# Top-k cross-attention in periods with two units in flight, and half of its marks on GpSimd

## The chip, the cores and the metric

One core of one Trainium2 chip runs one program: two transformer layers over 2048 tokens of 256 channels. The metric is the device time of the program in microseconds, the median of the runs. Engines: PE (TensorE), ACT (ScalarE), DVE (VectorE), POOL (GpSimd) and SP (SyncE, which issues the transfers here).

## The reference, cut to what matters

The first layer is window self-attention, top-k cross-attention and a gated MLP, the second self-attention, masked cross-attention and an MLP. The change is in the top-k cross-attention: 16 heads of 16 channels, 2048 queries, 1601 context rows, and for each query only its 16 largest scores enter the softmax.

```python
def _topk_cross_attn(h, ctx, w_q, b_q, w_kv, b_kv, w_co, b_co):
    q = (h @ w_q + b_q).reshape(B, L, H, D)
    kv = (ctx @ w_kv + b_kv).reshape(B, Lc, 2, H, D)
    k, v = (kv[:, :, 0], kv[:, :, 1])
    scores = jnp.einsum('bqhd,bkhd->bhqk', q, k) / jnp.sqrt(jnp.float32(D)).astype(h.dtype)
    top_s, top_i = jax.lax.top_k(scores, TOPK)
    attn = jax.nn.softmax(top_s, axis=-1)
    vg = jnp.take_along_axis(v_bh[:, :, None, :, :], top_i[..., None], axis=3)
    o = jnp.einsum('bhqk,bhqkd->bqhd', attn, vg).reshape(B, L, C)
    return o @ w_co + b_co
```

## The kernel before

The stages of the program run one behind the other: setup, layer norm, projection, window attention, output projection, layer norm, projection, the top-k attention (from about 420 to 1883 us of the span), a check of its selection, output projection, MLP, and then the second layer, whose self- and cross-attention use the same function `attention` without `topk`.

The top-k attention works in units: one head `h` and one block `c` of 512 queries, 16 x 4 = 64 units. A unit has four rows (tiles) of 128 queries. Stage A: for each row PE makes the 128 x 1601 scores (`stage_a`, L794, four matmuls into four PSUM banks; there is one such set of banks, so a row waits for the copy of the row before). ACT copies them to SBUF (`copy`, L919). DVE selects (`select`): 20 MAX8 over 80 scores each give 160 candidates (`cand`, L1008), from which MAX8, MATCH_REPLACE8 and MAX8 give the 16th largest, the threshold (L1014, L1018, L1024). Then every score below the threshold is marked with 2^127: for rows 0 and 2 by DVE (L1050), for rows 1 and 3 by ACT (a steep Relu, `mark`, L927, with a threshold that DVE multiplies in L1048). DVE also splits the negated row maxima into three bf16 parts (`split_step`, L505 to L511); PE transposes them, ACT copies them out (`max_out`, L911) and SP sends them as three rows into `q_stack` (`max_rows`, L748).

Stage B: for each of 13 blocks of 128 context rows PE makes the transposed scores less their maxima (`stage_b`, L810) and subtracts the marks in four small matmuls (L814). The results alternate between two PSUM banks, so a block waits for the exponential two blocks back. ACT takes the exponentials (`prob`, L935, eight SBUF slots), PE multiplies them with the values (`values`, L828, four blocks side by side), ACT copies the sums out (`sums_out`, L941), PE transposes them (L839), DVE adds the four groups (L1082), inverts (L1090) and divides (L1095). DVE also counts how many candidates reach the threshold in each row (L1057) and keeps edges and thresholds; behind the stage `check_selection` finds units in which the candidates may have missed a score, and `redo_selection` computes such units again.

The order on each engine is written out by hand in `emit` of each block: while stage B of one unit runs, stage A and the selection of the next unit run beside it (`LEAD = 1`). On DVE two rows' scans follow one another, then the small instructions of the two rows, then the mark. Eight units are one turn of a hardware loop. Semaphores order the engines; GpSimd only copies the values of a head (`copy_v`, L768).

Of the kernel before, what the change touches and what calls it, by code (L numbers as in the profile page):

```python
# [19 lines left out]
BF16 = mybir.dt.bfloat16  # L20
U8 = mybir.dt.uint8
I32 = mybir.dt.int32
ALU = mybir.AluOpType
# [28 lines left out]
B_ROWS = STACK + 4  # L52
# [42 lines left out]
def build(nc, d):  # L95

    ctx = ExitStack()
    with ctx:
# [37 lines left out]
        mask_rows = sb("mask_rows", [1, 2, TOK], BF16)  # L136
# [5 lines left out]
        neg_max = sb("neg_max", [P, 2, NT])  # L142
# [11 lines left out]

        q_dram = nc.dram_tensor("q_rows", [C, STACK // D, TOK], BF16, kind="Internal").ap()
# [11 lines left out]
        cand = hT_flat[:, 2 * S_PAD:2 * S_PAD + QT * CANDS].rearrange("p (i n) -> p i n", i=QT)  # L167
# [3 lines left out]
        counts, edges, thrs = (w_qkv[:, 1, i * NQT:(i + 1) * NQT] for i in range(3))  # L171
        bad = w_qkv[:, 0, 0:NQT]
        bad2 = w_qkv[:, 0, NQT:2 * NQT]
        unit_bad = w_qkv[:, 0, 2 * NQT:2 * NQT + UNITS]
        up_to = work[0:UNITS, 0:UNITS]
        marks = scratch[:, 2 * S_PAD:6 * S_PAD].bitcast(BF16).rearrange("p (s n) -> p s n", s=2 * QT)
        probs = work[:, :].rearrange("p (s n) -> p s n", s=PT_SLOTS)
        hidden = work[:, :].rearrange("p (s n) -> p s n", s=HB)
        part_f32 = work[:, 0:2 * QC].rearrange("p (s n) -> p s n", s=2)
# [5 lines left out]
        stored = sem("stored")  # L185
        max_T_ps = ps[:, 7, 0:P // 2].bitcast(BF16)
# [5 lines left out]
        def setup():  # L192
# [10 lines left out]
            with nc.Block() as block:  # L203
                @block.sync
                def _(sp):
# [15 lines left out]
                    sp.wait_ge(mask_put, 32)  # L221
# [276 lines left out]
        def split_step(dve, n, i, step, base, done):  # L498


            top, rest = neg_max[:, 0, 0:n], neg_max[:, 1, 0:n]
            part = [max_parts[:, i * n:(i + 1) * n] for i in range(3)]
            dve.wait_ge(step, base + 1 + i)
            if i == 0:
                nc.vector.tensor_copy(part[0], top).then_inc(step, 1)  # L505
            elif i == 1:
                nc.vector.tensor_tensor(rest, top, part[0], ALU.subtract).then_inc(step, 1)
            elif i == 2:
                nc.vector.tensor_copy(part[1], rest).then_inc(step, 1)
            else:  # L510
                nc.vector.tensor_tensor(part[2], rest, part[1], ALU.subtract).then_inc(done, 1)  # L511

        def split_max(dve, n, step, base, done):
            for i in range(4):
# [3 lines left out]
        def window_attention(pfx):  # L518
# [22 lines left out]
            with nc.Block() as block:  # L541
                @block.sync
                def _(sp):
                    def max_rows(h, e):
                        sp.wait_ge(mT_out, h + 1)
                        for part in range(3):
# [24 lines left out]
                def _(pe):  # L571
                    def stage_a(h, e):

                        pe.wait_ge(loaded[e], (h - e) * 16 + 32)
                        wait(pe, step, 4 * h - 3)
# [23 lines left out]
                    def emit(h, e, left):  # L599
# [4 lines left out]
                        pe.wait_ge(mrow_in, 48 * (h + 1))  # L604
# [23 lines left out]
                def _(act):  # L628
                    def max_out(h):
                        act.wait_ge(mT_ok, h + 1)  # L630
                        wait(act, mrow_in, 48 * h)
                        act.activation(max_T[0:3 * NT, :], max_T_ps[0:3 * NT, :], ACT.Copy).then_inc(mT_out, 1)
# [945 lines left out]
```

## Time and profile before

| what | value |
|---|---|
| median of three runs | 4113.73 us (4102.67 to 4122.03) |
| the profiled execution, its time | 4101.27 us |
| its span in the profile | 4099.6 us |
| PE busy in the span | 3393.2 us (83%) |
| DVE busy | 2953.1 us (72%) |
| ACT busy | 2412.4 us (59%) |
| POOL busy | 103.3 us (3%) |
| TensorE's granted clock, mean | 0.875 |

Busy times are of one execution; instructions of one engine that overlap count once. A line number is that of the kernel above; in a helper it is the helper's. "idle before" is the time in which the engine did nothing just ahead of the instruction, and the name behind the arrow is what ended it.

### The profile page before, as it was taken

What the parts mean: (1) busy time and instruction counts of PE and PEld (TensorE: products, weight loads), DVE (VectorE), ACT (ScalarE), POOL (GpSimd) and SP (SyncE); (2) the same over time, 40 slices, a digit from 0 to 9 for tenths busy, and PEclk for the clock granted to TensorE, in tenths of its full rate; (3) what the DMA queues carried; (4) which work ended last, traced back from release to release, by engine and by line L of the source; (5) the groups of instructions that cost most, each with busy time, mean ns of one, the idle gap of its engine ahead of it and who ended that gap; (6) DMA issues with size and microseconds to landing.
All of it is one profiled execution on the core that took longest, in us unless ns stands there. A gap on an engine that the chain in (4) does not pass through costs nothing. (4 is left out here: it accounts for less than half of the span.)

```text
span 4099.6 us, 69298 instructions
## 1 busy us (share of the span) xinstructions
PE 3393.2 (83%) x18661; PEld 1458.3 (36%) x18662; DVE 2953.1 (72%) x10569; ACT 2412.4 (59%) x3825; POOL 103.3 (3%) x179
## 2 busy tenths in 40 slices
PE   6667677777777788775977999999997799999989
PEld 5454233333333333333543222322224233333346
DVE  3436789888889888895226888888876688888841
ACT  1322577777767766773112777777773466666641
POOL 0001000000000000001000000000001000000011
PEclk8657688888889877887997999999998899999989
DMA  3422000000000000000014000000002100000000
GB/s 138 152 74 98 27 8 14 10 8 9 8 9 8 9 16 8 8 1 32 0 41 135 13 17 16 16 16 16 16 9 98 34 15 14 21 14 14 14 1 21
DMA packets 87127, 120.78 MB, mean 29 GB/s; under 512 B 15120, under 2 KB 72474, under 8 KB 86300
## 3 DMA queue, kind: packets, MB, share of 16 engines
q1 hardware_dynamic: 81659, 111.51, 8.7%
q10 hardware_dynamic: 5152, 5.71, 0.4%
q8 instruction: 120, 1.97, 0.2%
q14 instruction: 196, 1.60, 0.1%
HBM read 66.70 MB, written 49.68 MB: 28 GB/s over the span
## 5 line engine op out<-in xcount | busy, mean ns | idle before, releaser
L935 ACT ACTIVATE work<-ps 128x512 f32<-128x512 f32 (+1 forms) x2688 | 1524.2, 596 | 614.8 <-PE ps L814 297.2
L810 PE MATMUL ps<-q_stack,k_stack 100*128 100x512 bf16 (+1 forms) x2688 | 1027.0, 404 | 286.6 <-ACT work L935 254.2
L992 DVE TENSOR_REDUCE part_max<-ps 128x1 f32<-128x1024 f32 (+1 forms) x1024 | 1085.6, 1101 | 169.2 <-PE ps L794 160.2
L794 PE MATMUL ps<-k_stack,q_stack 97*128 97x512 bf16 (+1 forms) x3072 | 842.2, 381 | 144.6 <-ACT hT L919 65.5
L828 PE MATMUL ps<-work,v_head 128*32 128x512 f32 (+1 forms) x5376 | 864.3, 650 | 11.6 <-issue 11.6
L810 PEld LDWEIGHTS ps<-q_stack,k_stack 100*128 100x128 bf16 (+1 forms) x2688 | 241.8, 100 | 1146.9 <-ACT work L935 965.0
L1008 DVE MAX8 hT<-scratch 128x8 f32<-128x80 f32 (+1 forms) x2560 | 378.9, 227 | 164.8 <-ACT scratch L919 145.0
L794 PEld LDWEIGHTS ps<-k_stack,q_stack 97*128 97x128 bf16 x3072 | 275.8, 103 | 490.9 <-issue 105.6
L1008 DVE MAX8 hT<-hT 128x8 f32<-128x80 f32 (+1 forms) x2560 | 374.0, 226 | 25.2 <-ACT hT L919 25.2
L814 PE MATMUL ps<-neg_ident,scratch 128*128 128x128 bf16 (+1 forms) x3328 | 367.6, 239 | 0.0
L814 PEld LDWEIGHTS ps<-neg_ident,scratch 128*128 128x128 bf16 (+1 forms) x3328 | 293.5, 109 | 128.4 <-issue 51.1
L828 PEld LDWEIGHTS ps<-work,v_head 128*32 128x32 f32 (+1 forms) x5376 | 138.9, 112 | 307.4 <-issue 243.7
L919 ACT ACTIVATE scratch<-ps 128x1601 f32<-128x1601 f32 x128 | 192.1, 1501 | 56.2 <-PE ps L794 56.2
L941 ACT ACTIVATE o_acc<-ps 128x512 f32<-128x512 f32 x192 | 114.2, 595 | 158.1 <-PE ps L828 152.8
L919 ACT ACTIVATE hT<-ps 128x1601 f32<-128x1601 f32 x128 | 192.5, 1504 | 18.7 <-PE ps L794 18.5
L1082 DVE TENSOR_REDUCE o_sum<-ps 128x68 f32<-128x272 f32 x192 | 84.1, 438 | 144.9 <-PE ps L839 144.7
L1426 PE MATMUL ps<-hT,scratch 128*128 128x512 f32 x384 | 170.4, 604 | 2.2 <-PEq L345 2.2
L397 PE MATMUL ps<-ident,tok 128*128 128x128 f32 x192 | 47.2, 427 | 96.2 <-DVE tok L376 96.2
L1455 DVE TENSOR_TENSOR tok<-ps,row_bc 128x256 f32<-128x256 f32 x32 | 13.6, 424 | 150.3 <-PE ps L1433 150.3
L839 PE MATMUL ps<-ident,o_acc 128*128 128x128 f32 x768 | 119.7, 279 | 2.1 <-ACT o_acc L941 2.1
L1433 PE MATMUL ps<-scratch,work 128*128 128x256 f32 x512 | 112.6, 381 | 6.7 <-DVE work L1467 3.6
L927 ACT ACTIVATE scratch<-hT,thr_steep 128x1601 bf16<-128x1601 f32 x64 | 103.9, 1623 | 6.9 <-issue 6.9
(161 smaller groups left out, 2740.1 us busy)
## 6 DMA issues: line engine op xcount, KB each, us to landing
q_stack<-q_rows SPq DMA_DIRECT2D x64, 384.0 KB, 3.6
q_rows<-work SPq DMA_DIRECT2D x32, 384.0 KB, 2.5
k_stack<-k_rows SPq DMA_DIRECT2D x32, 384.0 KB, 4.4
k_rows<-work SPq DMA_DIRECT2D x28, 384.0 KB, 2.5
k_stack<-k_rows SPq DMA_DIRECT2D x32, 300.2 KB, 4.0
q_stack<-max_T SPq DMA_DIRECT2D x576, 1.0 KB
q_rows<-work SPq DMA_DIRECT2D x32, 256.0 KB, 2.9
k_rows<-work SPq DMA_DIRECT2D x28, 256.0 KB, 2.9
```

What stands on the lines that cost most here:

```text
L794: last = nc.tensor.matmul(ps[:, bank + (k0 - lo) // 512, 0:w], q_stack[0:A_ROWS, e, q:q + P], k_stack[0:A_ROWS, e, k0:k0 + w], start=True, ...
L810: last = nc.tensor.matmul(out, k_stack[0:B_ROWS, e, u * P:u * P + w], q_stack[0:B_ROWS, e, c * QC:(c + 1) * QC], start=True, stop=True)
L814: last = nc.tensor.matmul(out[:, i * P:(i + 1) * P], marks[:, (c % 2) * QT + i, u * P:u * P + w], neg_ident[:, :], start=False, stop=True, ...
L828: nc.tensor.matmul(ps[GROW * j:GROW * (j + 1), 6, :], v_head[0:w, e, u, :], probs[0:w, slot_of(e, c, u), :], start=(u < 4), stop=(u + 4 >= ...
L839: last = nc.tensor.transpose(ps[:, 7, i * P:(i + 1) * P], o_acc[:, c % 2, i * P:(i + 1) * P], ident[:, :])
L919: act.activation(row_scores[i][:, 0:nk], ps[:, 0:4, :].rearrange("p b n -> p (b n)")[:, 0:nk], ACT.Copy).then_inc(copied, 1)
L935: act.activation(probs[0:w, slot_of(e, c, u), :], ps[0:w, bank_of(e, c, u), :], ACT.Exp).then_inc(p_ok, 1)
L941: act.activation(o_acc[:, c % 2, :], ps[:, 6, :], ACT.Copy).then_inc(acc_out, 1)
L992: nc.vector.reduce_max(part_max[:, c % 2, a:a + 1], s, axis=AX.X).then_inc(a_read, 1)
L1008: last = nc.vector.max(cand[:, i, j * PART_TOP:(j + 1) * PART_TOP], row_scores[i][:, bound[j]:bound[j + 1]])
L1426: last = nc.tensor.matmul(ps[:, 2 * (n % 2) + s, :], w1[:, k, s * HID + b * P:s * HID + (b + 1) * P], hT[:, k, c * QC:(c + 1) * QC], start ...
L1433: last = nc.tensor.matmul(ps[:, 4 + t % 4, 0:C], hidden[:, b, (t % QT) * P:(t % QT + 1) * P], w_down[:, b, :], start=(b == 0), stop=(b == ...
```

## The change

The top-k attention leaves `attention` and gets a function of its own, `topk_attention`, in which a period has instructions of up to four units: `cur`, whose rows are scored and selected, `p1`, the unit before it, whose marks and maxima are finished and whose stage B begins, `p2`, the one before that, whose stage B ends and whose sums go out, and `nxt`, whose first two rows PE scores and whose row 0 ACT copies. Two empty periods drain it at the end. The marks of rows 0 and 2 are made by GpSimd from the threshold in `tops`, and GpSimd also divides. DVE's small instructions of one row stand between the scans of the next. The four counts of a unit become one (`note`, over 4 x 160 candidates), kept for each unit, and the check compares it with 64. `cand` has its own tile with two buffers. In all attentions the negated maximum is split into two bf16 parts, not three, with two rows sent, not three. The mask row goes through DRAM.

```diff
-B_ROWS = STACK + 4
+B_ROWS = STACK + 3
...
-        mask_rows = sb("mask_rows", [1, 2, TOK], BF16)
+        cand = sb("cand", [P, 2, QT, CANDS])
...
+        mask_dram = nc.dram_tensor("mask_row", [1, CTX], BF16, kind="Internal").ap()
...
                 nc.vector.tensor_copy(part[0], top).then_inc(step, 1)
-            elif i == 1:
-                nc.vector.tensor_tensor(rest, top, part[0], ALU.subtract).then_inc(step, 1)
-            elif i == 2:
-                nc.vector.tensor_copy(part[1], rest).then_inc(step, 1)
             else:
-                nc.vector.tensor_tensor(part[2], rest, part[1], ALU.subtract).then_inc(done, 1)
+                nc.vector.tensor_tensor(part[1], top, part[0], ALU.subtract).then_inc(done, 1)
...
-                        for part in range(3):
+                        for part in range(2):
...
-        attention("top", CTX, topk=True)
+        topk_attention("top")
```

Of `topk_attention`, which is new: GpSimd's part, the orders of PE, ACT and DVE in one period, and the instructions of DVE that are new.

```diff
+    def mark(at, i):
+        g = number(at)
+        pool.wait_ge(top_ok, 2 * g + i // 2 + 1)
+        wait(pool, st_ok, KB * (g - 1))
+        pool.sem_inc(passed, 1)
+        nc.gpsimd.tensor_scalar(marks[:, (at[2] % 2) * QT + i, 0:nk], row_scores[i][:, 0:nk],
+                                tops[:, at[2] % 2, i, TOPK - 1:TOPK], UNMARK, ALU.is_lt, ALU.mult).then_inc(marks_d, 1)
+    def period(cur, p1, p2, nxt):
+        if cur and cur[2] == 1 and not (isinstance(cur[0], int) and cur[0] + 1 >= H):
+            copy_v(cur[0] + 1, 1 - cur[1])
+        if cur:
+            mark(cur, 0)
+            mark(cur, 2)
+        if p2:
+            divide(p2)
...
+    def period(cur, p1, p2, nxt):
+        if p2:
+            stage_b(p2, 8)
+            stage_b(p2, 9)
+            values(p2, (4, 5, 6, 7))
+        if cur:
+            stage_a(cur, 2)
+        if p1:
+            transpose_max(p1)
+        if p2:
+            stage_b(p2, 10)
+            stage_b(p2, 11)
+            stage_b(p2, 12)
+        if cur:
+            stage_a(cur, 3)
+        if p1:
+            stage_b(p1, 0)
+            stage_b(p1, 1)
+        if p2:
+            values(p2, (8, 9, 10, 11, 12))
+        if p1:
+            stage_b(p1, 2)
+        if nxt:
+            stage_a(nxt, 0)
+        if p1:
+            stage_b(p1, 3)
+            stage_b(p1, 4)
+        if p2:
+            transpose_out(p2)
+        if p1:
+            stage_b(p1, 5)
+            stage_b(p1, 6)
+        if nxt:
+            stage_a(nxt, 1)
+        if p1:
+            values(p1, (0, 1, 2, 3))
+            stage_b(p1, 7)
...
+    def period(cur, p1, p2, nxt):
+        if cur:
+            copy(cur, 1)
+        if p2:
+            prob(p2, 8)
+            prob(p2, 9)
+        if p1:
+            mark(p1, 3)
+            max_out(p1)
+        if p2:
+            prob(p2, 10)
+        if cur:
+            copy(cur, 2)
+        if p2:
+            prob(p2, 11)
+            prob(p2, 12)
+        if p1:
+            prob(p1, 0)
+            prob(p1, 1)
+        if cur:
+            copy(cur, 3)
+        if p2:
+            sums_out(p2)
+        if p1:
+            prob(p1, 2)
+        if cur:
+            mark(cur, 1)
+        if p1:
+            prob(p1, 3)
+            prob(p1, 4)
+        if nxt:
+            copy(nxt, 0)
+        if p1:
+            prob(p1, 5)
+            prob(p1, 6)
+            prob(p1, 7)
...
+    def scan(at, i, j0, j1):
+        h, e, c = at
+        g = number(at)
+        if j0 == 0:
+            dve.wait_ge(copied, QT * g + i + 1)
+            if i == 0:
+                wait(dve, kept, g - 1)
+            dve.sem_inc(passed, 1)
+        for j in range(j0, j1):
+            last = nc.vector.max(cand[:, c % 2, i, j * PART_TOP:(j + 1) * PART_TOP],
+                                 row_scores[i][:, bound[j]:bound[j + 1]])
+        if j1 == PARTS:
+            last.then_inc(scanned, 1)
...
+    def topped(at, i):
+        dve.wait_ge(t_step, 3 * (QT * number(at) + i) + 3)
+        dve.sem_inc(top_ok, 1)
...
+    def note(at):
+        h, e, c = at
+        g = number(at)
+        here = bass.ds(g * QT, QT)
+        dve.wait_ge(t_step, 3 * QT * (g + 1))
+        wait(dve, kept, g - 1)
+        nc.vector.scalar_tensor_tensor(
+            reached, cand[:, c % 2, :, :], 0.0, tops[:, c % 2, :, TOPK - 1:TOPK].to_broadcast([P, QT, CANDS]),
+            ALU.add, ALU.is_ge, accum_out=count_now[:, c % 2:c % 2 + 1]).then_inc(counted, 1)
+        nc.vector.tensor_reduce(edges[:, here], cand[:, c % 2, :, PART_TOP - 1::PART_TOP], axis=AX.X, op=ALU.max)
+        nc.vector.tensor_copy(thrs[:, here], tops[:, c % 2, :, TOPK - 1])
+        dve.wait_ge(counted, g + 1)
+        nc.vector.tensor_copy(counts[:, bass.ds(g, 1)], count_now[:, c % 2:c % 2 + 1]).then_inc(kept, 1)
...
+    def period(cur, p1, p2, nxt):
+        if cur:
+            scan(cur, 0, 0, 3)
+        if p1:
+            top(p1, 3)
+        if cur:
+            scan(cur, 0, 3, 5)
+        if p1:
+            negate(p1)
+            rest(p1, 3)
+        if cur:
+            scan(cur, 0, 5, 7)
+        if p1:
+            split(p1, 0)
+            next_top(p1, 3)
+            split(p1, 1)
+        if cur:
+            scan(cur, 0, 7, 10)
+        if p1:
+            steep(p1, 3)
+        if cur:
+            scan(cur, 0, 10, PARTS)
+        if p1:
+            note(p1)
+        for i in range(1, QT):
+            if cur:
+                scan(cur, i, 0, 3)
+                top(cur, i - 1)
+                scan(cur, i, 3, 6)
+                rest(cur, i - 1)
+                scan(cur, i, 6, 9)
+                next_top(cur, i - 1)
+                scan(cur, i, 9, 12)
+                if i == 2:
+                    steep(cur, 1)
+                else:
+                    topped(cur, i - 1)
+            if i == 3 and p2:
+                add_groups(p2)
+            if cur:
+                scan(cur, i, 12, 15)
+            if i == 3 and p2:
+                invert(p2)
+            if cur:
+                scan(cur, i, 15, PARTS)
```

## Rows read from the trace of the kernel before

**Rows 1.** start:end, length; busy PE, PEld, DVE, ACT, POOL; PEclk; DMA (core 0).

```profile
448.00:1864.95 1416.95, 1103.76 (x7042) 484.06 (x7043) 1229.53 (x7408) 1042.52 (x1322) 5.97 (x14) 0.83 0.03 9
1006.00:1018.00 12.00, 11.26 (x43) 4.03 (x41) 10.13 (x63) 6.99 (x9) 0.00 (x0) 0.50 0.00 1
1735.09:1756.15 21.06, 14.40 (x112) 6.74 (x112) 19.42 (x119) 17.54 (x22) 0.00 (x0) 1.00 0.00 1
2250.00:3000.00 750.00, 731.06 (x3950) 221.99 (x3951) 626.65 (x912) 561.08 (x1032) 5.95 (x14) 0.98 0.06 17
```

**Rows 2.** Source view, line 927: count; ns min/median/max; first and last start.

```profile
L927 ACT ACTIVATE scratch<-hT,thr_steep x64: 1615/1623/1632, 448.0 to 1865.0; 128x1601 bf16<-128x1601 f32 x64
```

**Rows 3.** Lines of 400 to 1900: count, busy us, mean ns, idle us, enders.

```profile
L1008 DVE MAX8 hT<-scratch 128x8 f32<-128x80 f32 (+1 forms) x2560 | 378.9, 227 | 164.8 <-ACT scratch L919 145.0 <-issue 18.9
L1008 DVE MAX8 hT<-hT 128x8 f32<-128x80 f32 (+1 forms) x2560 | 374.0, 226 | 25.2 <-ACT hT L919 25.2
...
L1057 DVE TENSOR_SCALAR_CACHE_REDUCE w_qkv<-hT,tops 128x160 f32<-128x160 f32 x256 | 81.3, 373 | 0.0
...
L509 DVE CAST max_parts<-neg_max 128x4 bf16<-128x4 f32 x64 | 9.6, 151 | 0.0
```

**Rows 4.** Lines of the whole span, shapes apart.

```profile
L1467 DVE SCALAR_TENSOR_TENSOR work<-ps,cols,o_acc 128x512 f32<-128x512 f32 x32 | 24.0, 750 | 90.3 <-PE ps L1426 90.3
```

**Rows 5.** Timeline of 1735 to 1757: start us, us, engine, line, operation.

```profile
1733.41 1.62 ACT L927 ACTIVATE scratch<-scratch,thr_steep 128x1601 bf16<-128x1601 f32 x1
...
1734.93 1.50 ACT L919 ACTIVATE scratch<-ps 128x1601 f32<-128x1601 f32 x1
...
1736.31 1.08 ACT L935 ACTIVATE work<-ps 128x512 f32<-128x512 f32 x2
...
1738.56 1.51 ACT L919 ACTIVATE scratch<-ps 128x1601 f32<-128x1601 f32 x1 [0.19 <-PE ps L794]
...
1740.30 0.85 PE L794 MATMUL ps<-k_stack,q_stack 97*128 97x512 bf16 x4
...
1749.24 1.06 PE L828 MATMUL ps<-work,v_head 128*32 128x512 f32 x8
...
1750.24 0.39 PE L810 MATMUL ps<-q_stack,k_stack 100*128 100x512 bf16 x1
...
1750.89 0.60 ACT L935 ACTIVATE work<-ps 128x512 f32<-128x512 f32 x1 [0.94 <-PE ps L814]
...
1753.68 1.05 DVE L1050 TENSOR_SCALAR scratch<-hT,tops 128x1601 bf16<-128x1601 f32 x1
...
1754.64 0.43 DVE L1082 TENSOR_REDUCE o_sum<-ps 128x68 f32<-128x272 f32 x1
```

**Rows 6.** Timeline of 1005 to 1018, a stretch at the lower clock.

```profile
1008.39 3.62 PE L828 MATMUL ps<-work,v_head 128*32 128x512 f32 x10
...
1011.94 1.51 PE L794 MATMUL ps<-k_stack,q_stack 97*128 97x512 bf16 x4
```

**Rows 7.** Lines of GpSimd, whole span.

```profile
L1401 POOL TENSOR_TENSOR x_res<-x_res,tok 128x256 f32<-128x256 f32 x96 | 69.6, 725 | 588.6 <-DVE tok L1458 310.8 <-DVE tok L1391 180.5 <-DVE tok L1387 95.5
L768 POOL COPY v_head<-v_sb 128x272 f32 (+1 forms) x48 | 20.2, 425 | 2956.6 <-PE ps L828 2708.9 <-POOLq L426 247.7
...
L259 POOL MEMSET v_sb<- 128x4352 f32 x1 | 3.7, 3724 | 0.0
```

**Rows 8.** Timeline of 321 to 327, DVE and GpSimd in the out-projection.

```profile
321.30 0.42 DVE L1391 TENSOR_TENSOR tok<-tok,gates 128x256 f32<-128x256 f32 x1
...
322.89 0.72 POOL L1401 TENSOR_TENSOR x_res<-x_res,tok 128x256 f32<-128x256 f32 x1 [0.36 <-DVE tok L1391]
...
323.18 0.72 DVE L1391 TENSOR_TENSOR tok<-tok,gates 128x256 f32<-128x256 f32 x1
```

**Rows 9.** Timeline of 1863.5 to 1869: the maxima on their way to stage B.

```profile
1864.79 0.25 ACT L911 ACTIVATE max_T<-ps 12x128 bf16<-12x128 bf16 x1
...
1868.13 0.38 PE L810 MATMUL ps<-q_stack,k_stack 100*128 100x512 bf16 x1 [1.97 <-DMA q_stack<-max_T]
```

More of the change, by code:

```diff
@@ L498, in split_step @@
         def split_step(dve, n, i, step, base, done):
-            top, rest = neg_max[:, 0, 0:n], neg_max[:, 1, 0:n]
-            part = [max_parts[:, i * n:(i + 1) * n] for i in range(3)]
+            top = neg_max[:, 0:n]
+            part = [max_parts[:, i * n:(i + 1) * n] for i in range(2)]
             dve.wait_ge(step, base + 1 + i)
@@ L746, in max_rows @@
                         sp.wait_ge(mT_out, NQC * h + c + 1)
-                        for part in range(3):
+                        for part in range(2):
                             sp.dma_start(q_stack[MAX_ROW + part:MAX_ROW + part + 1, e, c * QC:(c + 1) * QC]
@@ L809, in stage_b @@
                         out = ps[0:w, bank_of(e, c, u), :]
-                        last = nc.tensor.matmul(out, k_stack[0:B_ROWS, e, u * P:u * P + w], q_stack[0:B_ROWS, e, c * QC:(c + 1) * QC],
-                                                start=True, stop=True)
-                        if topk:
-                            for i in range(QT):
-                                last = nc.tensor.matmul(out[:, i * P:(i + 1) * P], marks[:, (c % 2) * QT + i, u * P:u * P + w],
-                                                        neg_ident[:, :], start=False, stop=True, skip_group_check=True)
-                        last.then_inc(st_ok, 1)
+                        nc.tensor.matmul(out, k_stack[0:B_ROWS, e, u * P:u * P + w], q_stack[0:B_ROWS, e, c * QC:(c + 1) * QC],
+                                         start=True, stop=True).then_inc(st_ok, 1)
                     def values(h, e, c, grp):
@@ L956, in emit @@
                         mx = (h + n, (e + n) % 2, (c + LEAD - 1) % NQC) if a_on or c + LEAD - 1 < NQC else None
-                        if topk:
-                            mark(h, e, c, QT - 1)
-                            if not first:
-                                sums_out(*prev)
-                            if a_on:
-                                copy(*ahead(h, e, c), 2)
                         for gi, grp in enumerate(groups):
@@ L1053, in note_counts @@
-                    def note_counts(h, e, c):
-                        g = NQC * h + c
-                        for i in range(QT):
-                            last = nc.vector.tensor_scalar(reached[:, i, :], cand[:, i, :], tops[:, c % 2, i, TOPK - 1:TOPK], None,
-                                                           ALU.is_ge, ALU.add, accum_out=counts[:, bass.ds(g * QT + i, 1)])
-                        last.then_inc(counted, 1)
-                    def note_edges(h, e, c):
-                        g = NQC * h + c
-                        here = bass.ds(g * QT, QT)
-                        nc.vector.tensor_reduce(edges[:, here], cand[:, :, PART_TOP - 1::PART_TOP], axis=AX.X, op=ALU.max)
-                        nc.vector.tensor_copy(thrs[:, here], tops[:, c % 2, :, TOPK - 1]).then_inc(checked, 1)
@@ L1221, in unit @@
                         sp.wait_ge(mT_out, m + 1)
-                        for part in range(3):
+                        for part in range(2):
                             sp.dma_start(q_stack[MAX_ROW + part:MAX_ROW + part + 1, 0, 0:QC].rearrange("o (t q) -> o t q", q=P),
```

457 lines of the change are left out of this document (272 added, 185 removed).

## The prediction, made before any run of the changed kernel

> **What bounds the kernel now.** I read the busy times by stretch first. In the top-k stage DVE is busy 1229.53 of 1416.95 us, PE 1103.76, ACT 1042.52, GpSimd 5.97 [rows 1]. Next the last of the four marks of each unit (a unit is one head and one block of 512 queries): 64 of them, first at 448.0, last at 1865.0 [rows 2], so a unit takes 1417.0/63 = 22.49 us. Per unit DVE then works 19.52 us and idles 2.97. The lines of the stage say what ends that idling: the scans (L1008) waited 164.8 and 25.2 us, 145.0 and 25.2 of it for ACT's copies of the score rows (L919), and 18.9 for nothing that the profile shows, which I take for restarts of the hardware loop [rows 3]. So a unit is DVE's work plus what DVE waits for ACT. TensorE's granted clock is 0.83 in the mean over the stage; there is a unit at 1.00 throughout (the 2.4 GHz level), of 21.06 us with PE busy 14.40, DVE 19.42 and ACT 17.54 [rows 1]. In the self-attention PE is busy 731.06 of 750 us [rows 1]: there DVE's small instructions and SP's queue have cover.
>
> **The change part by part.** Outside the top-k stage: the row maximum is split into two bf16 parts where there were three, so two small DVE instructions, one transfer of each max_rows and one row of the stage-B contraction go. In the self- and cross-attention PE covers that; in the window attention a head waits for its loads, not for the split. I set all of it at 0, and the mask's detour through DRAM too (it is loaded ahead of a wait that stood there before); together they can hardly be worth more than 128 units x 2 x 0.15 us = 38 us if PE's cover were gone (a split step is 151 ns) [rows 3].
>
> DVE's work per unit. Off go two marks of 0.96 us each, start to start (1753.68 to 1754.64) [rows 5], the four counts (81.3/64 = 1.27), and three small instructions, two split steps and the division (3 x 9.6/64 = 0.45) [rows 3]: 3.64. On come one scalar_tensor_tensor over 640 elements and a copy of one column. Such an instruction over 512 took 750 ns [rows 4]; 750 x 640/512 = 0.94 is a ceiling, since its fixed start doesn't grow; I take 0.85, and 0.15 for the copy. Since neighbours overlap by some tenths, I book net 2.55, and DVE's work comes to 17.0. The 80 scans stay, 752.9/64 = 11.8 us of it [rows 3]; that they are now woven with the other instructions I cost at nothing, since they already follow each other without a gap.
>
> GpSimd's marks. No row shows such a compare-and-multiply on GpSimd. Bounds for 1601 elements: its memset of 4352 took 3.724 us, 0.856 ns an element, so 1.4 us; its two-tensor add of 256 took 725 ns, 2.83 an element with its start, so 4.5 us; its copy of 272 took 425 ns, 1.56, so 2.5 [rows 7]. A mark has one tensor in and one out, as the copy: 2.5. Two marks, one division and a quarter of a copy are some 6 us of GpSimd's unit, far from a bound; it has to be late to matter.
>
> Who waits for these marks? In DVE's new order row 0 takes about 5.2 us (20 scans of 2.9, the previous unit's small instructions, the count), a further row about 4.1, and a threshold is there some 2.6 us into the next row: that of row 0 at about 7.9 us, that of row 2 at 15.9 after the unit's first copy. By ACT's order (below) the next unit's row-0 copy, which overwrites the scores, is due at 16.6, row 2's copy at 25.7, and the first stage B of the unit, for which PE waits on all marks, at 28. A mark of up to 8 us hides in front of these.
>
> But DVE itself can be stopped. In the out-projection a DVE multiply of two SBUF tensors takes 0.42 us alone (321.30) and 0.72 when it starts in a GpSimd add (323.18, the add from 322.89 to 323.61): it ended 0.29 us after the add did [rows 8]. SBUF — State Buffer in the Trainium skill (SBUF: two separate sides) calls this an exclusive lock that DVE's two-port modes take as well; the trace agrees as far as two SBUF inputs go. So while GpSimd marks, DVE's second split step and its count would wait, and everything queued behind them on DVE, the scans too. Whether a small one-input instruction is stopped as well no row shows; I take the worse, that it is. The second mark starts at about 16.1, and the next unit's negate comes at 19.15: free up to a mark of 3.05 us. The first mark starts at 8.1, the steep threshold of row 1 comes at 11.9: free up to 3.8. At 2.5 nothing is lost.
>
> ACT's chain then sets the unit. Start to start ACT needs 1.38 for a copy (1734.93 to 1736.31), 1.52 for a mark (1733.41 to 1734.93), 0.49 for an exponential behind another, some 0.65 for the sums and the maxima [rows 5]: 4 x 1.38 + 2 x 1.52 + 13 x 0.49 + 0.65 = 15.6. In the new order two of the thirteen exponentials stand where PE has not yet reached their scores. (a) The third behind the copy of the next row 0: PE first does stage A of row 1 (from 0.22 after the copy's end, 0.85 long: 1740.07 to 1740.30), four value products (1.00, 1749.24 to 1750.24), then stage B, whose exponential starts 0.65 later (1750.24 to 1750.89) [rows 5]: 2.72 after the copy's end, and ACT's other two are done at 0.86, so ACT stands 1.86. (b) The first of the next unit's, behind stage A of row 3: 0.22 + 0.85 + 0.65 = 1.72 against 0.86, so 0.86. Together 15.6 + 1.86 + 0.86 = 18.3, above DVE's 17.0.
>
> The maxima's transfers are to be in for that stage B. Before, three took 3.09 us from the copy (1865.04) to the matmul (1868.13) [rows 9]; two spare a third of the 1.8 us of issues, so 2.5, and 2.8 are there.
>
> To 18.3 I add 0.3 for loop restarts (18.9/63 above) and 0.3 for stretches at the low clock. That last term lies between 0 and 22.49 - 21.06 = 1.4, what the mean unit now loses to the one at full clock; I take the low part since the new order leaves PE fewer and shorter waits. The unit: 18.9, and the gain 64 x (22.49 - 18.9) = 230 us. The drain at the end I leave as it is: it has the same steps behind the last scan. The profiled execution took 4101.27 us around a span of 4099.6; 4101 - 230 = 3871. The median shown, 4113.73, lies 0.3% above the profiled one, so the forecast for a median is **3882**.
>
> **The rivals.**
> *The clock (12 in 100).* If PE is granted 1.2 GHz through most of the unit, stage A takes 1.51, as where the clock is 0.50 [rows 1, 6], the value products about twice as long (ten instructions in 3.62 there [rows 6]; eight in 1.00 at full clock [rows 5]) and stage B about twice: (a) grows by 2.1, (b) by 1.2. 18.3 + 3.3 + 0.3 = 21.9, and 4101 - 64 x 0.6 = 4063, 4075 as a median. For it: the stage's mean of 0.83. Against it: PE's work of 14 us is spread over 18, not 22.
> *DVE sets it (12 in 100).* If PE gets ahead at (a) and (b), DVE's 17.0 + 0.3 is left: 4101 - 64 x 5.2 = 3768, 3780 as a median. The unit at full clock speaks for it a little: ACT waits are short there.
> *GpSimd stops DVE (7 in 100), the other side.* With a mark of L us, DVE's unit becomes 17.0 + 0.3 + (L - 3.05) + (L - 3.8). It reaches 22.49 at L = 6.0, 3.8 ns an element, above the slowest GpSimd row (2.83). At L = 7 it is 24.5: 4101 + 64 x 2.0 = 4229, 4242 as a median. For it: a compare followed by a product may run slower than any GpSimd row here; against it: it would have to be more than twice the copy's rate. At the upper bound of the rows, 4.5 us, it is 19.5, within the range. The GPSIMD Engine Reference of the Trainium skill (Performance versus the Vector engine) speaks against the move: it keeps elementwise work on VectorE as the faster engine, and puts a body with data-dependent branching at some 12 cycles an element at 1.2 GHz, by which a mark would take an estimated 16 us; no row here shows such a body.
> *The re-timing doesn't bite (3 in 100).* If PE, ACT and DVE chase one another in the new order as in the old, DVE's idle time grows by what its work shrinks, and the time stays within 0.5% of 4114. Against: the second unit of scores in flight was not there before, and `cand` has two buffers.
>
> **How the numbers follow.** The likeliest case (66 in 100) has its own range: unit 18.3 to 20.0 (18.3 + 0.3 + 1.4), that is 3833 to 3942, as medians 3843 to 3954. Ranges for 8 in 10 reach down to the DVE case and up part of the way to the clock case: 3785 to 3995. It takes in a mark anywhere between 1.4 and 4.5 us. What can be told from no change is about 0.5%, 20 us. Faster: 66 + 12 + 12 = 90; same: 3; slower: 7.
>
> **What would show it.** Units of 18 to 20 us by the starts of ACT's last mark; GpSimd marks of 2 to 3 us; DVE's split step, negate and count with no long instances; DVE busy about 17 a unit; ACT's idle time behind two places, the third exponential after row 0's copy and the first of a new unit; granted clock above 0.9 in the stage; the other stages unchanged to a few us. I am wrong if a mark is over 4 us, if DVE's two-input instructions show a few us each, if the clock stays near 0.8, or if units flagged by the new count are computed again behind the stage.

## The result, and the profile after

Measured beside the kernel before, four runs each: before 4115.48 us (4102.67 to 4122.03), after **4052.31 us** (4041.27 to 4055.29), ratio 0.9845, 95% interval 0.9814 to 0.9876. Faster by 63 us, where 230 were forecast; 4052 lies above the forecast's range of 3785 to 3995. The profiled execution took 4054.83 us around a span of 4053.3.

By stage, from each stage's first and last instruction: the top-k attention took 417.6 to 1883.6 before and 418.1 to 1775.4 after, 109 us less; the function `redo_selection` behind it took 23.3 us before and 87.1 after, 64 us more; everything else together moved by under 3 us. So two things are to be explained: why the stage gave back half of what was forecast, and where the 64 us come from.

The windows view of the kernel after (columns as in [rows 1]): the stage from the first to the last mark of row 3, two short stretches within it, and `redo_selection`.

```profile
445.57:1752.65 1307.08, 1037.09 (x7015) 461.87 (x7015) 1164.52 (x6793) 1007.74 (x1318) 740.33 (x202) 0.87 0.04 10
...
1258.00:1271.00 13.00, 9.71 (x76) 4.49 (x69) 11.98 (x76) 12.49 (x17) 6.21 (x2) 1.00 0.01 2
...
1272.83:1276.62 3.79, 3.79 (x18) 1.12 (x18) 3.32 (x11) 0.92 (x2) 3.62 (x2) 0.55 0.02 4
...
1780.70:1867.80 87.10, 28.93 (x112) 8.95 (x112) 30.72 (x30) 15.15 (x19) 0.43 (x1) 0.62 0.01 5
```

The unit is 1307.08/63 = 20.75 us (22.49 in [rows 2]; 18.9 forecast). DVE is busy 18.48 of it (19.52 in [rows 1]; 17.0 forecast), ACT 16.0, GpSimd 11.75. The source view has the reasons (count; ns min/median/max; first and last start; forms): row 3's mark on ACT, GpSimd's mark of row 0, DVE's negate of the maxima, and its steep threshold.

```profile
L1211 ACT ACTIVATE scratch<-hT,thr_steep x64: 1631/1652/1655, 445.6 to 1752.7; 128x1601 bf16<-128x1601 f32 x64
...
L1068 POOL TENSOR_SCALAR scratch<-scratch,tops x64: 5695/5700/5704, 431.2 to 1738.7; 128x1601 bf16<-128x1601 f32 x64
...
L1312 DVE TENSOR_SCALAR neg_max<-tops x64: 151/2067/3548, 440.6 to 1748.2; 128x4 f32<-128x4 f32 x64
...
L1321 DVE TENSOR_SCALAR thr_steep<-tops x128: 124/132/153, 434.9 to 1752.5; 128x1 f32<-128x1 f32 x128
```

A mark takes 5.70 us, every time. The negate, an instruction of 0.15, takes 2.07 in the median and up to 3.55. The lines of the stage (count; busy us, mean ns; idle us before them, and what ended it):

```profile
L1219 ACT ACTIVATE work<-ps 128x512 f32<-128x512 f32 x816 | 456.6, 598 | 218.0 <-PE ps L1117 216.9
L1279 DVE MAX8 cand<-hT 128x8 f32<-128x80 f32 x2520 | 414.4, 227 | 30.6 <-ACT hT L1203 29.8 <-issue 0.2
L1279 DVE MAX8 cand<-scratch 128x8 f32<-128x80 f32 x2510 | 407.4, 225 | 89.7 <-ACT scratch L1203 76.6 <-issue 10.7
...
L1203 ACT ACTIVATE scratch<-ps 128x1601 f32<-128x1601 f32 x124 | 187.4, 1511 | 47.1 <-POOL scratch L1068 34.8 <-issue 12.3
...
L1331 DVE SCALAR_TENSOR_TENSOR w_qkv<-cand,tops 128x640 f32<-128x640 f32 x64 | 51.3, 801 | 0.0
```

The scans still wait 106 us for copies (170 in [rows 3]), ACT's exponentials 217 us for PE, and there is a new wait, 35 us of copies for GpSimd's marks. One unit end in the timeline shows it all together:

```profile
1268.76 1.65 ACT L1211 ACTIVATE scratch<-scratch,thr_steep 128x1601 bf16<-128x1601 f32 x1
...
1270.48 5.70 POOL L1068 TENSOR_SCALAR scratch<-hT,tops 128x1601 bf16<-128x1601 f32 x1 [1.31 <-DVEq L1306]
...
1270.95 0.39 PE L1114 MATMUL ps<-q_stack,k_stack 99*128 99x512 bf16 x1 [0.79 <-ACT work L1219]
...
1271.23 1.55 ACT L1203 ACTIVATE scratch<-ps 128x1601 f32<-128x1601 f32 x1
1271.32 0.16 DVE L1353 RECIPROCAL o_rec<-o_sum 128x4 f32<-128x4 f32 x1
...
1272.83 1.16 PE L1093 MATMUL ps<-k_stack,q_stack 97*128 97x512 bf16 x4 [0.78 <-ACT scratch L1203]
...
1273.92 1.94 PE L1133 MATMUL ps<-work,v_head 128*32 128x512 f32 x8
1274.26 1.95 DVE L1312 TENSOR_SCALAR neg_max<-tops 128x4 f32<-128x4 f32 x1
...
1274.69 1.73 DVE L1293 MATCH_REPLACE8 w_o<-tops,cand 128x160 f32<-128x160 f32 x1
1275.79 0.61 PE L1114 MATMUL ps<-q_stack,k_stack 99*128 99x512 bf16 x1
...
1276.84 0.60 ACT L1219 ACTIVATE work<-ps 128x512 f32<-128x512 f32 x1 [3.09 <-PE ps L1117]
1277.33 1.50 ACT L1203 ACTIVATE scratch<-ps 128x1601 f32<-128x1601 f32 x1
```

GpSimd's second mark runs to 1276.18. The negate starts in it at 1274.26 and ends at 1276.21; the MATCH_REPLACE8 behind it, otherwise 0.31 us, shows 1.73 and ends 0.21 us after the negate. The reciprocal at 1271.32, in the same mark, is not held up. Of the 64 negates 63 started inside a mark, and each of these ended 0.022 to 0.026 us after it. At the same time PE, which had stood idle twice for 0.8 us while ACT marked and copied, goes on at a granted clock of 0.55 in the mean, mostly the lower level, 1.2 GHz (it had 1.00, 2.4 GHz, from 1258 to 1271). Stage A then takes 1.16 us and the value products 1.94 (0.85 and 1.06 in [rows 5]), and ACT stands 3.09 us at the place that the prediction calls (a).

Lastly the waits of GpSimd (total us, times, longest), and a line of `redo_selection` after, of which the kernel before has none:

```profile
POOL scratch L1068 <- PE ps L1117: 180.7, 36, 10.1
```

```profile
L1574 DVE MAX8 tops<-ps 128x8 f32<-128x1601 f32 x4 | 7.3, 1826 | 20.9 <-PE ps L1503 20.9
```

Four rows are searched over all 1601 scores: one unit is computed again, its engines one behind the other (28.93, 30.72, 15.15 and 0.43 us busy make 75 of the 87.10), at a granted clock of 0.62 in the mean.

### The profile page after: what moved, and what is told of

It reads as the page before. It is cut to its first block and busy times, and to the rows that moved or that the text cites. A ratio compares the mean times of both kernels' runs of the same rounds, so it can differ in the third digit from the quotient of the medians.

```text
span 4053.3 us, 69065 instructions
## 1 busy us (share of the span) xinstructions
PE 3361.0 (83%) x18773; PEld 1446.9 (36%) x18774; DVE 2872.7 (71%) x9671; ACT 2393.9 (59%) x3844; POOL 850.4 (21%) x372
## 5 line engine op out<-in xcount | busy, mean ns | idle before, releaser
L804 PE MATMUL ps<-q_stack,k_stack 99*128 99x512 bf16 (+1 forms) x1856 | 663.6, 389 | 45.8 <-ACT work L887 31.1
L788 PE MATMUL ps<-k_stack,q_stack 97*128 97x512 bf16 (+1 forms) x2048 | 561.5, 367 | 49.9 <-DMA k_stack<-k_rows 42.7
L1279 DVE MAX8 cand<-scratch 128x8 f32<-128x80 f32 (+1 forms) x2560 | 415.3, 225 | 102.1 <-ACT scratch L1203 89.0
L1114 PE MATMUL ps<-q_stack,k_stack 99*128 99x512 bf16 (+1 forms) x832 | 357.9, 430 | 129.5 <-ACT work L1219 117.1
L1279 DVE MAX8 cand<-hT 128x8 f32<-128x80 f32 (+1 forms) x2560 | 420.8, 226 | 30.6 <-ACT hT L1203 29.8
L1068 POOL TENSOR_SCALAR scratch<-scratch,tops 128x1601 bf16<-128x1601 f32 x64 | 364.8, 5700 | 336.2 <-DVEq L1306 183.4
L804 PEld LDWEIGHTS ps<-q_stack,k_stack 99*128 99x128 bf16 (+1 forms) x1856 | 154.7, 97 | 698.8 <-ACT work L887 600.5
L1093 PE MATMUL ps<-k_stack,q_stack 97*128 97x512 bf16 (+1 forms) x1024 | 250.6, 374 | 171.8 <-ACT scratch L1203 95.0
L1068 POOL TENSOR_SCALAR scratch<-hT,tops 128x1601 bf16<-128x1601 f32 x64 | 364.8, 5699 | 88.5 <-DVEq L1306 60.6
L762 POOL COPY v_head<-v_sb 128x272 f32 (+1 forms) x32 | 13.5, 427 | 1583.2 <-PE ps L817 1413.6
L1114 PEld LDWEIGHTS ps<-q_stack,k_stack 99*128 99x128 bf16 (+1 forms) x832 | 87.2, 105 | 331.9 <-ACT work L1219 185.4
L1093 PEld LDWEIGHTS ps<-k_stack,q_stack 97*128 97x128 bf16 x1024 | 87.1, 104 | 324.4 <-ACT scratch L1203 158.8
L1661 POOL TENSOR_TENSOR x_res<-x_res,tok 128x256 f32<-128x256 f32 x96 | 69.8, 727 | 630.7 <-DVE tok L1718 310.5
```

What stands on the lines that cost most here:

```text
L788: last = nc.tensor.matmul(ps[:, bank + (k0 - lo) // 512, 0:w], q_stack[0:A_ROWS, e, q:q + P], k_stack[0:A_ROWS, e, k0:k0 + w], start=True, ...
L804: nc.tensor.matmul(out, k_stack[0:B_ROWS, e, u * P:u * P + w], q_stack[0:B_ROWS, e, c * QC:(c + 1) * QC], start=True, stop=True).then_inc( ...
L1068: nc.gpsimd.tensor_scalar(marks[:, (at[2] % 2) * QT + i, 0:nk], row_scores[i][:, 0:nk], tops[:, at[2] % 2, i, TOPK - 1:TOPK], UNMARK, ALU. ...
L1093: last = nc.tensor.matmul(ps[:, k0 // 512, 0:w], q_stack[0:A_ROWS, e, q:q + P], k_stack[0:A_ROWS, e, k0:k0 + w], start=True, stop=True)
L1114: nc.tensor.matmul(out, k_stack[0:B_ROWS, e, u * P:u * P + w], q_stack[0:B_ROWS, e, c * QC:(c + 1) * QC], start=True, stop=True)
L1279: last = nc.vector.max(cand[:, c % 2, i, j * PART_TOP:(j + 1) * PART_TOP], row_scores[i][:, bound[j]:bound[j + 1]])
```

## The experiments

Each ran beside the kernel before: E1 to E4 in one session, E5 to E8 in a second, E9 in a third, E10 and E11 in a fourth. The median of the kernel before was 4111 to 4124 us, so runs of different sessions are best compared by their ratios. "Unit" is the stretch between the first and the last mark of row 3, over 63.

| run | what | us | ratio to before, 95% | unit |
|---|---|---|---|---|
| E1 | before, window maxima in two parts | 4170.89 | 1.0130 (1.0068 to 1.0193) | 22.66 |
| E2 | after, window maxima in three parts | 3986.00 | 0.9678 (0.9640 to 0.9716) | 20.68 |
| E3 | E2, negate by a reduce | 3969.83 | 0.9654 (0.9609 to 0.9699) | 20.38 |
| E4 | E2, marks of rows 0 and 2 by DVE | 3908.36 | 0.9494 (0.9457 to 0.9530) | 19.34 |
| E5 | E4, value products first | 3869.57 | 0.9386 (0.9351 to 0.9421) | 18.74 |
| E6 | E2, value products first | 3965.41 | 0.9614 (0.9579 to 0.9648) | 20.25 |
| E7 | E6, row 2 marked by DVE | 3860.49 | 0.9364 (0.9331 to 0.9397) | 18.66 |
| E8 | E2, GpSimd's mark of one operation | 3938.62 | 0.9551 (0.9515 to 0.9588) | 19.92 |
| E9 | E7, GpSimd on row 1 | 3867.07 | 0.9375 (0.9347 to 0.9402) | 18.82 |
| E10 | E9, DVE's mark later | **3811.39** | 0.9265 (0.9240 to 0.9291) | 17.94 |
| E11 | E7, DVE's mark later | 3850.25 | 0.9359 (0.9332 to 0.9387) | 18.53 |

### E1 and E2: the unit computed again

```diff
 # E1: window attention of the kernel before (E2 is the reverse in the kernel after)
-for part in range(3):
+for part in range(2):
...
-k_stack[0:B_ROWS, e, ...], q_stack[0:B_ROWS, e, ...]
+k_stack[0:B_ROWS - 1, e, ...], q_stack[0:B_ROWS - 1, e, ...]
```

> The kernel before, with the row maxima of the window attention alone split into two bf16 parts where there were three; the top-k attention is untouched. Rounding theory (the coarser maxima change last bits of what the first stage hands on, and by that a tie at the 16th place falls in some unit): one unit, or a few, is computed again behind the stage, for about 55 us each, so 4115 + 55 = 4170 us. Count theory (the one count for each unit, which this kernel doesn't have, flags a unit that is sound): no unit computed again, 4115 us within 0.5%.

> The changed kernel, with the window attention's maxima in three parts again; everything else as changed. Rounding theory: no unit is computed again, the idle stretch behind the stage goes, 4052 - 56 = 3996 us. Count theory: a unit is still computed again, 4052 us within 0.5%.

E1 brings the unit to a kernel that has the old top-k attention and four counts a unit; here is its search over all scores:

```profile
L1319 DVE MAX8 tops<-ps 128x8 f32<-128x1601 f32 x4 | 7.3, 1826 | 20.8 <-PE ps L1248 20.8
```

In E2 the function behind the stage is empty again (windows view):

```profile
1780.20:1803.40 23.20, 0.00 (x0) 0.00 (x0) 0.00 (x0) 0.00 (x0) 0.00 (x0) 0.50 0.00 1
```

Both ways round it is the window attention's third bf16 part. The unit costs 57 us in E1 (28 to 79 by the interval) and its going saves 66 in E2 (from 4052.31, a median of another session; 69 by the ratios). The count theory falls. Which test of the selection flags the unit no trace shows, and on other inputs the coarser maxima might flag none, or the finer ones one. E3 to E11 keep three parts in the window.

### E3: another instruction for the negate

```diff
-nc.vector.tensor_scalar(neg_max[:, 0:QT], tops[:, at[2] % 2, :, 0], -1.0, None, ALU.mult).then_inc(m_step, 1)
+nc.vector.tensor_reduce(neg_max[:, 0:QT], tops[:, at[2] % 2, :, 0:1], axis=AX.X, op=ALU.max, negate=True).then_inc(m_step, 1)
```

> As the run with the window's maxima in three parts, and DVE negates the four row maxima with a tensor_reduce (max over one element, negated) in place of a tensor_scalar. Theory A (the tensor_scalar is stopped until GpSimd's mark ends, and those 2.0 us a unit set the unit): the negate takes about 0.2 us, the unit falls from 20.75 to about 18.8, some 125 us less than the other run, about 3870. Theory B (ACT's chain with PE at place (a), at the low clock, sets the unit, and the stop lies beside it): the negate is short too, but the unit stays at 20 or more, at most 40 us less. Theory C (the stop moves on): the split's copy, 0.9 us behind, is stopped in its place for about 1.1 us, and the unit falls by 0.9 at most, some 60 us.

The lines of the stage in E3 (busy us, mean ns, idle):

```profile
L512 DVE CAST max_parts<-neg_max 128x4 bf16<-128x4 f32 x64 | 96.6, 1509 | 0.0
...
L1322 DVE TENSOR_REDUCE neg_max<-tops 128x4 f32<-128x4 f32 x64 | 9.0, 141 | 0.0
```

The reduce isn't stopped (141 ns, 62 of the 64 inside a mark). The split's cast behind it is: 1509 ns, where E2 has 146. Theory C, with 16 us instead of 60: DVE was given 0.7 us a unit and the unit fell by 0.30; the rest came back as waits for ACT's copies (104 us in E2, 125 here). By time alone the step is small: the intervals of the two ratios overlap.

### E4: the marks on DVE again

```diff
-if cur:
-    mark(cur, 0)        # GpSimd
-    mark(cur, 2)
...
                                 scan(cur, i, 15, PARTS)
+                                if i != 2:
+                                    mark(cur, i - 1)   # DVE
```

> As the run with the window's maxima in three parts, with the marks of rows 0 and 2 made by DVE again, each behind the scans of the next row; GpSimd only divides and copies values. Theory A (the GpSimd marks give with one hand and take with the other: they spare DVE 1.9 us a unit and stop it for 2.0): the unit stays at 20.75 within 0.4, within 25 us of the other run. Rival (the marks on GpSimd carry the gain that there is): the unit grows by 1.9, 120 us more. Rival B (ACT's chain sets the unit, DVE has room): no change either, but then DVE's idle time shrinks by 1.9 a unit and its waits for ACT's copies with it.

No theory expected the sign: 78 us less than E2. The stage in E4, and its scans and exponentials:

```profile
445.54:1663.76 1218.22, 985.88 (x7014) 444.57 (x7015) 1158.04 (x6919) 1000.34 (x1318) 24.22 (x76) 0.91 0.04 11
```

```profile
L1218 ACT ACTIVATE work<-ps 128x512 f32<-128x512 f32 x816 | 456.7, 601 | 184.4 <-PE ps L1116 183.6
L1278 DVE MAX8 cand<-hT 128x8 f32<-128x80 f32 x2520 | 413.8, 227 | 17.2 <-ACT hT L1202 17.0
L1278 DVE MAX8 cand<-scratch 128x8 f32<-128x80 f32 x2510 | 408.3, 228 | 28.1 <-issue 19.4 <-ACT scratch L1202 6.1
```

DVE is as busy with its own two marks (18.38 a unit) as when stopped by GpSimd's (18.53 in E2): what is spared is lost at the negate. Beyond that DVE's waits for copies fall from 104 us in E2 to 23, as ACT's copies no longer wait for late GpSimd marks (35 us in E2) and ACT's exponentials wait 36 us less for PE. So the change without GpSimd's marks and with three parts in the window gains 205 us, and moving the marks to GpSimd gives back 78 of them. Beside the new order the 205 hold the single count, the division on GpSimd and the two-part maxima outside the window; no run takes these apart.

### E5 and E6: place (a)

```diff
-if nxt:
-    stage_a(nxt, 1)
 if p1:
     values(p1, (0, 1, 2, 3))
+if nxt:
+    stage_a(nxt, 1)
+if p1:
     stage_b(p1, 7)
```

> As the run with the marks of rows 0 and 2 on DVE (3908 us, unit 19.34), and in PE's order the value products of blocks 0 to 3 stand ahead of the next unit's stage A of row 1, not behind it. There ACT's exponential of block 7 waited 3.47 us for PE (stage A and the products took 1.52 and 1.94 at the lower clock). Theory (place (a), with the clock that falls ahead of it, sets ACT's chain): the products fill PE's wait for the row-0 copy, block 7 comes about 2 us earlier, the clock stays up, ACT's waits for stage B fall from 188 us to under 110, and the unit goes to DVE's work of 18.4 to 18.6: 45 to 60 us less, about 3855. Rival (DVE sets the unit already, and ACT's waits lie beside it): ACT's waits fall, the unit stays within 0.2 of 19.34, at most 15 us.

> As the run with the window's maxima in three parts and the marks on GpSimd (3986 us, unit 20.68), with the same exchange in PE's order. Theory A (place (a) at the lower clock sets the unit, the stop of DVE lies beside it): the unit falls to 19.0 to 19.5, 75 to 105 us less. Theory B (the 5.7 us marks set it: mark 0 starts late, the row-0 copy and DVE's negate wait for marks): the unit stays above 20.3, at most 25 us less, and the copies' wait for GpSimd stays at 35 us or grows.

The exponentials in E5, then the exponentials, the negate and ACT's mark of row 3 in E6:

```profile
L1219 ACT ACTIVATE work<-ps 128x512 f32<-128x512 f32 x816 | 455.0, 598 | 122.2 <-PE ps L1116 121.3
```

```profile
L1230 ACT ACTIVATE work<-ps 128x512 f32<-128x512 f32 x816 | 455.3, 597 | 117.4 <-PE ps L1127 116.5
...
L1323 DVE TENSOR_SCALAR neg_max<-tops 128x4 f32<-128x4 f32 x63 | 161.4, 2563 | 0.0
...
L1222 ACT ACTIVATE scratch<-hT,thr_steep 128x1601 bf16<-128x1601 f32 x63 | 103.0, 1634 | 65.9 <-DVE thr_steep L1332 65.9
```

With DVE's marks the exchange takes 39 us off (44 by the ratios; 45 to 60 expected) and leaves DVE idle for 0.5 us a unit. With GpSimd's marks ACT's waits for PE are nearly halved (219 us in E2), but only 21 us come (26 by the ratios), close to Theory B: the scans begin earlier in the mark and the negate is stopped for longer (2563 against 2217 ns in the same stretch of E2). What PE no longer costs ACT comes back in part through DVE: ACT's mark of row 3 waits 66 us for its steep threshold, which DVE makes behind the negate; in E2 that wait was 8. So two chains of nearly one length lie side by side here, ACT with PE at the lower clock and DVE with the stop, and either shortened alone (E3, E6) brings 16 to 26 us. No run shortens both by these two edits at once.

### E8: what sets 5.70 us

GpSimd's mark is a compare alone here, and PE subtracts these rows with an identity of 2^127.

```diff
-tops[:, at[2] % 2, i, TOPK - 1:TOPK], UNMARK, ALU.is_lt, ALU.mult).then_inc(marks_d, 1)
+tops[:, at[2] % 2, i, TOPK - 1:TOPK], None, ALU.is_lt).then_inc(marks_d, 1)
...
-neg_ident[:, :], start=False, stop=True, skip_group_check=True)
+(neg_ident if i % 2 else neg_mark)[:, :], start=False, stop=True, skip_group_check=True)
```

> As the run with the window's maxima in three parts and the marks on GpSimd (3986 us), with GpSimd's mark made by a compare alone (marks of 1.0, and PE subtracts these rows with an identity of 2^127 in place of 1): it tells what sets GpSimd's 5.70 us. If the two operations are two passes, the mark takes about 2.9 us, ends before DVE's negate, the stop of 2.1 us goes and the unit falls to 18.5 to 19.5, some 75 to 140 us less. If the price is per element whatever the operations, the mark stays at 5.6 to 5.7 and the time within 15 us of 3986.

The mark in the source view of E8, and the negate in its lines:

```profile
L1080 POOL TENSOR_SCALAR scratch<-scratch,tops x64: 4329/4331/4335, 431.7 to 1687.2; 128x1601 bf16<-128x1601 f32 x64
```

```profile
L1324 DVE TENSOR_SCALAR neg_max<-tops 128x4 f32<-128x4 f32 x63 | 57.1, 906 | 0.0
```

Neither expectation: the second operation costs 1.37 us, 0.855 ns an element, which is also the memset's in [rows 7], and the first with everything else 4.33. With marks of 4.33 us the negate falls from 2.2 to 0.9 us, the copies' wait for GpSimd from 35 to 17 us in all, and the time by 47 us (52 by the ratios). The price of a long mark is paid through these two waits; this run does not part them.

### E7, E9, E10, E11: a mark where it stops nothing

E7 lets GpSimd mark row 0 alone; DVE marks row 2 behind row 3's scans. In E9 GpSimd marks row 1 and ACT rows 0 and 3. In E10 and E11 DVE's mark stands behind the steep threshold of row 3, which falls into the next period. In all four DVE's mark also waits until GpSimd's mark of the same unit is done (`marks_d` counts both).

```diff
-    mark(cur, 0)
-    mark(cur, 2)
+    mark(cur, 0)     # E7, E11; mark(cur, 1) in E9, E10
...
                         if p1:
                             steep(p1, 3)
+                            mark(p1, 2)      # E10, E11
...
                                 scan(cur, i, 15, PARTS)
+                                if i == 3:
+                                    mark(cur, 2)     # E7, E9
```

> Row 0 marked by GpSimd, row 2 by DVE behind the scans of row 3, the window's maxima in three parts, the exchange in PE's order. No GpSimd mark is under way when DVE negates and splits, so the stop should go: negate 0.15 us. DVE's work is 18.4 less one mark of 0.96: 17.4. Theory (DVE's work sets the unit once the stop and place (a) are gone): unit 17.5 to 18.2, about 3815, less than with both marks on DVE by 40 or more. Rival (a GpSimd mark costs what it spares: it is still late for the row-0 copy, and the copy's wait comes back on PE and ACT): unit no shorter than with both marks on DVE, 18.4 or more.

> As the run with half the marks on GpSimd (3860 us, unit 18.66), with the rows exchanged: GpSimd marks row 1, ACT rows 0 and 3, DVE row 2. In that run the row-0 copy waited 36.4 us and DVE's mark 17.5 us in all for GpSimd's mark of row 0, which itself waited 200 us for PE (its marks are free only when the unit two back is through stage B), and units alternate between 16.8 and 19 to 24. A mark of row 1 starts some 4 us later by its threshold, past PE's stage B, and what needs it, the next row-1 copy, comes some 4 us later too. Theory (the late start of GpSimd's mark is what is left of the loss): these waits go, the unit falls to 17.6 to 18.2, about 3800 to 3830 us. Rival (the restarts of the loop and the low clock behind them make the alternation): the waits go, and the unit stays within 0.2 of 18.66.

> As the run with GpSimd on row 1 (3867 us, unit 18.82), with DVE's mark of row 2 moved behind the steep threshold of row 3, some 4 us later. In that run DVE stood 35.3 us in all before that mark, for GpSimd's mark of row 1 to end. Theory (DVE's order sets the unit: 17.5 of work and this wait): the wait goes, the unit falls to 18.0 to 18.3, 3815 to 3835 us. Rival (ACT's chain sets it: 16.0 us of work and 2.8 of waits for PE, most of it where the clock is low, which is 18.8): DVE's wait goes and comes back in front of the scans, the unit stays within 0.2 of 18.82.

> As the run with half the marks on GpSimd (row 0 on GpSimd, 3860 us, unit 18.66), with DVE's mark of row 2 moved behind the steep threshold of row 3. DVE's wait of 17.5 us for GpSimd's mark goes. Theory (DVE's order): unit 18.4, some 15 us less. Rival (the row-0 copy's wait of 36 us for the late GpSimd mark, and ACT behind it, sets the unit): no change within 10 us.

The copies and the negate in E7; DVE's mark in E9; the scans in E11:

```profile
L1213 ACT ACTIVATE scratch<-ps 128x1601 f32<-128x1601 f32 x124 | 188.0, 1516 | 49.7 <-POOL scratch L1078 36.4 <-issue 13.4
...
L1330 DVE TENSOR_SCALAR neg_max<-tops 128x4 f32<-128x4 f32 x63 | 9.8, 155 | 0.0
```

```profile
L1323 DVE TENSOR_SCALAR scratch<-hT,tops 128x1601 bf16<-128x1601 f32 x63 | 66.6, 1057 | 44.4 <-POOL scratch L1078 35.3 <-issue 8.9
```

```profile
L1289 DVE MAX8 cand<-scratch 128x8 f32<-128x80 f32 x2510 | 413.4, 234 | 56.5 <-ACT scratch L1213 43.9 <-issue 10.7
```

In E7 the stop is gone (155 ns), but row 0's copy still waits 36 us for a mark that starts late, and the unit missed its forecast of 17.5 to 18.2; E7 is only 9 us under E5, as its rival had it. E9 took that wait away and put another in its place, DVE's own mark held until GpSimd's is done: no gain, and a miss. E11 removes that second wait alone from E7. Its median is 10 us lower, but its ratio only 0.0005, some 2 us, well within the intervals: no gain is shown. The row-0 copy still waits 34 us for GpSimd there, and DVE's scans now wait 44 us for the copies that they scan (9 in E7). E10 has neither wait for long (10.5 us and nothing), and the time falls to 3811.39 us, 39 us under E11 in the same session and just below the 3815 to 3835 of its first theory; its rival, a unit that stays at 18.82, falls. That is 300 us under the kernel before (4111.31 in the same session), and by the two ratios 5.9% under the kernel after. The stage of E10, and its exponentials and copies:

```profile
444.36:1574.49 1130.13, 932.02 (x7019) 434.13 (x7018) 1093.92 (x6857) 999.46 (x1318) 381.53 (x139) 0.95 0.04 11
```

```profile
L1229 ACT ACTIVATE work<-ps 128x512 f32<-128x512 f32 x816 | 456.4, 604 | 88.5 <-PE ps L1126 88.1
...
L1213 ACT ACTIVATE scratch<-ps 128x1601 f32<-128x1601 f32 x124 | 188.8, 1523 | 23.9 <-issue 13.3 <-POOL scratch L1078 10.5
```

DVE works 17.36 of 17.94 us, and the granted clock of the stage is 0.95, the highest of all runs. E10 is some 50 us under E5 by the ratios, but no run moves DVE's mark of row 2 in E5 in the same way, so how much of this GpSimd's one mark brings is open.

## Why the prediction was wrong

**Which way and how much.** Faster was right; the size was not. By medians the change is three parts: the new order with all that came beside it -205 us (E4), the marks on GpSimd +78 (E2 over E4), the window's maxima +66 (after over E2). Forecast were -230, with the marks counted as part of the gain and the maxima at nothing.

**The step that failed first: GpSimd's mark, taken as 2.5 us.** It measured 5.70, outside its bounds of 1.4 to 4.5. The upper bound came from a two-tensor add, 2.83 ns an element; a compare and a product with one input run at 3.56. The GPSIMD Engine Reference of the Trainium skill (Performance versus the Vector engine) keeps elementwise work on VectorE, and the trace agrees: 1.04 us on DVE (E4) against 5.70; its body with data-dependent branching, an estimate of 16 us, is not what this compare runs. The slowest row seen isn't a bound for an operation that no row shows. That it would be over 4 us stood among what makes the forecast wrong.

**"At 2.5 nothing is lost" fell with it, and the GpSimd rival came in, by half.** By its rule a mark of 5.70 stops DVE for 2.65 us at the negate and 1.90 at the steep threshold. Measured: 2.02 (2175 ns less 150) and nothing; the threshold takes 134 ns in the mean inside a mark (50 of the 128 start in one) and 130 outside. The break-even of 6.0 us was therefore too near, and the rival's slower end did not come. Its sum for 5.70 is 21.85 us a unit and 4072 as a median; that this is near 4052 is luck, as it holds a stop that didn't happen and lacks the second computation. The prediction had no row for one-input instructions and took the worse for both. The trace now sorts them: a TENSOR_SCALAR and a CAST of four columns are stopped until the mark ends, a TENSOR_SCALAR of one column, TENSOR_REDUCE, RECIPROCAL and MAX8 are not. SBUF — State Buffer in the Trainium skill (Who interferes with whom) says that copy, cast and tensor_scalar can take the pair of ports that GpSimd uses, and tensor_reduce not; E3 agrees with both halves, 1509 ns for the cast and 141 for the reduce.

**The first mark's start, put at 8.1 us with nothing to wait for.** GpSimd also waits for PE to be through stage B of the unit two back: 36 waits, 181 us in all. That wait stands in the code, and the prediction left it out of the sum. Row 0's mark starts 11.4 us in the mean after the end of the unit's first copy (5.7 to 17.3 over the units). With its 5.70 us that makes the next unit's copy of row 0 late, 35 us in all.

**ACT's chain, 18.3.** Its work was right (16.0 against 15.6). Its waits for PE were sized at 1.86 + 0.86 = 2.7 a unit and measured 217/63 = 3.4, since the clock stayed at 0.87 in the mean and fell at place (a) itself, where above 0.9 was forecast. In the unit shown, stage A took 0.31 us more and the products 0.94 more than in [rows 5], which makes 3.1 of the 1.86; 3.09 was measured. E5 shows that the place was right: the exchange there took ACT's waits from 184 to 122 us and some 40 us off the time. ACT's unit as measured: 16.0 of work, 3.4 for PE's scores, 0.55 for GpSimd's marks (34.8/63), 0.4 for PE's sums (23.9/63), 0.35 for steep thresholds and for nothing that the profile shows, together 20.7. The prediction had 15.6, 2.7 with 0.3 for the clock, nothing, nothing and 0.3. That shortening either DVE's or ACT's part alone brings little is the two chains side by side (E3 and E6).

**DVE's work, 17.0.** Without the stop it is 18.48 - 2.02 = 16.5; the term was good, and so was the scalar_tensor_tensor (0.85 taken, 0.80 measured).

**"Other stages: 0" failed for one reason that isn't a time of an instruction.** The two-part maxima cost nothing to compute, as booked; their rounding makes one unit be computed again, 57 to 69 us. That was named as a way to be wrong, but for the new count, and without a price. No row of before shows such a unit; what its trace did show is that the path lies behind the stage, with nothing beside it.

**The other rivals.** The clock rival's time, 4075, is near the measured one, but its mechanism is only a part of it: the lower clock lengthens place (a), yet the stage's clock is higher than before (0.87 against 0.83), and the marks (78 us) and the second computation (64 to 69) make up most of the loss. DVE setting the unit came nearest in E5 and E10, where DVE idles 0.46 and 0.58 us of a unit. The median for the range's lower end, 3833, should read 3845 by the 0.3% used for the others, not 3843; nothing rests on it.

## What to carry to other kernels

When work moves to an engine for which no row shows the operation, measure that operation first, or forecast with a bound well above the slowest row; and list every wait in front of it. Work on GpSimd is not free for DVE when it merely fits in the time: place it so that no two-input instruction [rows 8], cast or tensor_scalar of several columns of DVE starts inside it. E7, where one mark in place of two is left on GpSimd and none lies over the negate, is 105 us under E6. An edit of a few bits of precision is an edit of time where a data-dependent path hangs on exact comparisons.

## What the runs showed of the hardware that was not expected

- GpSimd's compare and multiply over 128 x 1601, f32 to bf16: 5.70 us (5.694 to 5.704), the compare alone 4.33; DVE's own takes 1.04.
- A stopped DVE instruction ends 0.022 to 0.026 us after GpSimd's, whatever is left of it, and the instruction behind it shows as long too (MATCH_REPLACE8 1.73 us in place of 0.31).
- Inside a GpSimd mark the f32 TENSOR_SCALAR of one column is not stopped (134 ns in the mean, 50 of them), the one of four columns is (up to 3.55 us). That the column count makes the difference no run isolates.
